# Expert gate rows spread over partitions by a transfer through DRAM instead of by matmul

## The edit

The spread matmuls and their ScalarE reads go. VectorE's gates stay float32 and are turned to eight rows by PE; ScalarE stores them, SP writes them to a DRAM buffer, and for each expert SP reads one row back to 128 partitions, into one of four SBUF slots (two of them new). "term" waits for that transfer. The "up" banks then serve only "up". SP's issues and GpSimd's copies become operations of their own in the merged order; the image loads become six operations of two transfers each. All entries of `TIMES` have new biases, some new durations, and the constants of the merge are new.

```diff
-        "moe": {... "gates": (2.548, 2.473, 7833.7), ... "spread": (0.331, 0.167, 1941.6), "spread_read": (0.497, 0.38, -2517.4), ...
+        "moe": {... "gates": (1.9, 1.85, 10094.3), ... "rows_out": (3.9, 0.5, 4000.2), "cb_load": (4.4, 0.5, -1008.6),
+            "x_load": (12.5, 2.52, 4630.5), "columns": (2.86, 2.8, 1865.4), ...
 def moe_ops(add, last, n, pixels):
     gate = add("pe", "gate", 0, last)
+    if n == 1:
+        images = [add("sp", "x_load", k, last) for k in range(len(PIECES) // 2)]
+        for b in range(NB):
+            pixels[b:] = [add("pool", "columns", b, images[-1])]
     ...
-            u = add("pe", "up", m, last, *bank_free())
+            u = add("pe", "up", m, last, *hid[-2:-1])
     ...
                 ct = add("act", "ct_read", 0, add("pe", "gateT", 0, parts))
+                ct = add("sp", "rows_out", 0, ct)
+                for k in range(SLOTS):
+                    cb.append(add("sp", "cb_load", k, ct))
-        c = add("pe", "spread", e, ct, *bank_free())
-        cb.append(add("act", "spread_read", e, c, *([term[e - 2]] if e >= 2 else [])))
-        ring.append(cb[-1])
+        if e + 1 >= 2 and e + SLOTS - 1 < E:
+            cb.append(add("sp", "cb_load", e + SLOTS - 1, term[e - 1]))
 ...
-YIELD = 0.085
-AHEAD = -69
-LOAD_COUNTS = 0.145
+YIELD = 0.226
+AHEAD = -14.8
+LOAD_COUNTS = 0
-ENGINES = ('pe', 'act', 'dve', 'pool')
+ENGINES = ('pe', 'act', 'dve', 'pool', 'sp')
 ...
+        gate_rows = nc.dram_tensor("gate_rows", [NG, E, NC], F32).ap()
-            G.cb = G.q
+            more = sb(f"gate_rows{t}", [D, SLOTS - 2, NC])
+            G.cb = [G.q[:, 0], G.q[:, 1], *(more[:, k] for k in range(SLOTS - 2))]
 ...
-                            pe.matmul(bank(G, r % 2), expertb[:, i, :], G.ct[:, :], start=True, stop=True)\
-                                .then_inc(S["up_psum"], 1)
 ...
-                                mm = pe.matmul(G.ps[:, 3, u * TT:(u + 1) * TT], G.cc[:, u, :],
-                                               identb[0:TT, 0:TT], start=True, stop=True)
+                                mm = pe.transpose(G.ps[0:E, 3, u * TT:(u + 1) * TT], G.lg[:, 2, u, :], ident[0:TT, 0:TT])
 ...
-                            act.activation(G.cb[:, i % 2, :], bank(G, r % 2), ACT.Copy).then_inc(S["up_read"], 1)
 ...
-                            link(dve.tensor_tensor(gt, c1, c2, ALU.add))
-                            p1, p2, p3 = (G.cc[:, :, 32 * k:32 * k + E] for k in range(3))
-                            link(dve.tensor_copy(p1, gt))
-                            link(dve.tensor_tensor(r2, gt, p1, ALU.subtract))
-                            dve.tensor_copy(p2, r2).then_inc(S["mid"], 1)
-                            dve.wait_ge(S["mid"], at["mid"] + 1)
-                            dve.tensor_tensor(p3, r2, p2, ALU.subtract).then_inc(S["parts"], 1)
+                            dve.tensor_tensor(gt, c1, c2, ALU.add).then_inc(S["parts"], 1)
 ...
+                        if op == "rows_out":
+                            sp.wait_ge(S["gateT"], at["gateT"] + 1)
+                            sp.dma_start(gate_rows[g], G.ct[:, :]).then_inc(S["gate_rows"], 16)
+                        elif op == "cb_load":
+                            sp.wait_ge(S["gate_rows"], at["gate_rows"] + 16)
+                            if i >= SLOTS:
+                                sp.wait_ge(S["term"], at["term"] + i - SLOTS + 1)
+                            sp.dma_start(G.cb[i % SLOTS], gate_rows[g, i:i + 1, :].to_broadcast([D, NC]))\
+                                .then_inc(S[f"cb_in{i % SLOTS}"], 16)
+                        elif op == "x_load":
+                            sp.wait_ge(S["h"], at["h"])
+                            load_images(sp, G, ..., PIECES[2 * i:2 * i + 2])
```

More of the change, by code:

```diff
@@ L41 @@
 LH = 4
+PIECES = [(b, half, c) for b in range(NB) for half in range(2) for c in range(CH)]
+SLOTS = 4
 TW = 3 * TT
@@ L67, in constants @@
     c["ones"] = np.ones((D, D), np.float32)
-    k = np.arange(D)
-    c["expert"] = np.stack([np.repeat(((k % 32 == e) & (k < 96))[:, None], D, 1) for e in range(E)], 1).astype(np.float32)
     c["mask_qk"] = np.stack([np.where(n > p + TT * t, -1e30, -n * lg * sqrt(D)) for t in range(2)], 1).astype(np.float32)
@@ L98 @@
 TIMES = {
[L99 to L138, removed]
@@ L139 @@
-    "tower_out": {"tower_out": (0.682, 0.622, 6866.4)},
+    "attn": {"av": (0.88, 0.81, -5544.2), "exp": (0.498, 0.381, 715.6), "o_sum": (0.373, 0.271, 488.5),
+        "o_read": (0.336, 0.216, -4641.1), "o_scale": (0.358, 0.272, -2081.2), "proj": (0.602, 0.429,
+        4592.7), "proj_add": (0.415, 0.331, 5490.5), "rsum": (0.771, 0.696, 7735.2), "st": (0.612,
+        0.543, -8252.1)},
+    "conv": {"conv": (2.817, 2.653, -6586.2), "zero": (0.127, 0.077, -785.7), "conv_h": (0.363, 0.303,
+        -1153.1)},
@@ new lines @@
+    "linear": {"av": (0.88, 0.81, 5375.3), "decay": (1.039, 0.963, -1402.1), "floor": (0.57, 0.486, -5899.6),
+        "k_scale": (0.57, 0.488, -5325.7), "norm": (0.831, 0.665, 3631), "o_read": (0.501, 0.401,
+        3995.1), "proj": (0.854, 0.69, -3106.6), "proj_add": (0.567, 0.507, -4281), "q_scale": (0.56,
+        0.5, -6718.4), "qk": (0.829, 0.665, -4484.7), "qk_square": (0.501, 0.381, -1300.2), "rnorm":
+        (1.19, 1.097, -1865.2), "st": (0.712, 0.742, 4941.4), "v": (1.037, 0.873, -6639.3), "v_read":
+        (0.597, 0.497, -896.4)},
@@ new lines @@
+    "ln_full": {"center": (0.905, 0.665, -4134.6), "center_read": (0.891, 0.778, -8123.3), "rstd": (1.081,
+        1.111, 2265.3), "scale": (0.566, 0.484, -1534.8), "stat": (0.829, 0.665, 7573.7)},
+    "ln_h": {"rstd": (0.751, 0.667, -1965.3), "scale": (0.36, 0.277, -1342.9), "square": (0.367, 0.259,
+        -906.2), "stat": (0.602, 0.432, 12499.8)},
+    "ln_z": {"rstd": (1.082, 0.994, -13202), "scale": (0.566, 0.506, 653.6), "square": (0.523, 0.423, 14640),
+        "stat": (0.829, 0.665, -4669)},
@@ new lines @@
+    "mlp": {"fc1": (0.5, 0.402, -1774), "fc2": (0.499, 0.338, 4208.6), "fc2_add": (0.42, 0.333, -16567),
+        "gelu": (0.584, 0.489, 14337.6)},
+    "moe": {"acc": (0.571, 0.488, 239.2), "ct_read": (0.49, 0.381, -6004.6), "down": (0.828, 0.665,
+        -23873.4), "gap_exp": (0.206, 0.112, 5886.2), "gate": (0.806, 0.662, 6625), "gateT": (0.505,
+        0.341, -9173.1), "gates": (1.9, 1.85, 10094.3), "hid_relu": (0.591, 0.474, 1378.8), "hid_tanh":
+        (0.591, 0.489, -2384.6), "rows_out": (3.9, 0.5, 4000.2), "cb_load": (4.4, 0.5, -1008.6),
+        "x_load": (12.5, 2.52, 4630.5), "columns": (2.86, 2.8, 1865.4), "term": (0.629, 0.538, -2174.8),
+        "top": (1.349, 1.379, -7192.5), "up": (0.828, 0.665, -6635.6)},
@@ new lines @@
+    "moe0_out": {"affine": (0.705, 0.608, 7146.5), "out_add": (0.571, 0.511, 5749.9), "rstd": (1.082, 1.112,
+        4061.3), "scale": (0.566, 0.506, 4589.3), "square": (0.532, 0.432, 12770.3), "stat": (0.933,
+        0.769, -416.8), "sum_z": (0.57, 0.51, 6979.5)},
+    "moe1_out": {"out_add": (0.57, 0.51, -17031.4), "out_read": (0.597, 0.497, -9707.8), "out_turn": (0.68,
+        0.517, 4826)},
+    "qkv": {"k_low": (0.627, 0.539, -16694.5), "k_read": (0.679, 0.564, -7187.2), "max": (0.968, 0.886,
+        -5554.7), "max_parts": (0.569, 0.401, -8024.3), "max_rows": (0.527, 0.364, 1619.1), "q_mask":
+        (0.67, 0.566, 571.1), "q_shift": (0.62, 0.537, -7515.6), "q_both": (0.629, 0.569, 4795.4), "qk":
+        (0.829, 0.665, 2067), "smax": (0.427, 0.356, 4611.7), "k_fix": (0.679, 0.659, -2274.9), "v":
+        (1.037, 0.967, 2422.8), "v_read": (0.636, 0.477, -6185)},
@@ new lines @@
+    "retention": {"av": (1.507, 1.345, -6699.3), "exp": (0.742, 0.642, -4301.2), "max": (0.56, 0.487, -14847.3),
+        "max_parts": (0.389, 0.329, -1198.6), "o_scale": (1.166, 1.094, 7284.4), "probsum": (1.505,
+        1.343, 5939), "q_read": (0.492, 0.381, -9318.5), "q_round": (0.367, 0.307, -6764.8), "qk":
+        (0.829, 0.665, -19035.3), "rsum": (1.018, 0.918, -13405.1), "smax": (0.51, 0.35, -15084.1),
+        "st": (1.463, 1.3, -1461.7), "v": (1.036, 0.873, -8104.5), "v_read": (0.597, 0.494, -3001)},
@@ L140 @@
+    "tower_out": {"tower_out": (0.682, 0.622, -6983.1)},
 }
@@ L161, in centered, with conv_ops @@
     return normalized(add, after, square=False)
-def conv_ops(add, last, n):
-    return [add("dve", "conv_h", b, add("pe", "conv", b, last)) for b in range(NB)]
+def conv_ops(add, last, pixels):
+    conv = [add("pe", "conv", b, last, *pixels[b:b + 1]) for b in range(NB)]
+    add("pool", "zero", 0, conv[-1])
+    return [add("dve", "conv_h", b, conv[b]) for b in range(NB)]
 def qkv_ops(add, last, n):
@@ L258, in linear_ops, with moe_ops @@
     return add("dve", "proj_add", 0, add("pe", "proj", 0, o))
-def moe_ops(add, last, n):
+def moe_ops(add, last, n, pixels):
     ft = F0 if n == 0 else F1
@@ L267, in moe_ops @@
     parts = add("dve", "gates", 0, eg)
-    ring, hid, down, term = [], [], [], []
-    def bank_free():
-        return ring[-2:-1]
+    hid, down, term = [], [], []
```

(128 more changed lines are left out.)

## What the kernel has to compute

```python
logits = jnp.einsum('bsh,he->bse', x, gate_w) + gate_b
topk_vals, topk_idx = jax.lax.top_k(logits, K)            # K = 2 of E = 8
topk_weights = jax.nn.softmax(topk_vals, axis=-1)
mask = jax.nn.one_hot(topk_idx, E, dtype=topk_weights.dtype)
weights = jnp.einsum('bske,bsk->bse', mask, topk_weights)
h = jax.nn.relu(jnp.einsum('bsh,ehf->bsef', x, w1) + b1)
expert_out = jnp.einsum('bsef,efh->bseh', h, w2) + b2
return jnp.einsum('bseh,bse->bsh', expert_out, weights)
```

## Baseline

| | |
|---|---|
| median of 3 runs | 6998.65 us (6995.78 to 7011.78) |
| profiled execution | 7017.05 us |
| its span | 7015.4 us |
| mean granted TensorE clock | 0.986 |
| PE busy | 6207.5 us, 88% |
| PE weight loads (PEld) | 3949.0 us, 56% |
| VectorE (DVE) | 3683.9 us, 53% |
| ScalarE (ACT) | 4982.5 us, 71% |
| GpSimd (POOL) | 550.1 us, 8% |
| DMA moved | 105.10 MB; main queue 10.5% of 16 engines' span |

### One profiled run, no edit

The page is one execution under the profiler, slowest core; times in us unless marked ns, Lnnn a source line. Parts: engine busy times, 40 slices in busy tenths (PEclk is TensorE's granted clock), DMA queues, the critical chain, the costliest instruction groups (busy, mean ns, idle before and its releaser), DMA issues. The chain is left out here.

```text
span 7015.4 us, 115421 instructions
## 1 busy us (share of the span) xinstructions
PE 6207.5 (88%) x41828; PEld 3949.0 (56%) x41828; DVE 3683.9 (53%) x8797; ACT 4982.5 (71%) x10490; POOL 550.1 (8%) x624
## 2 busy tenths in 40 slices
PE   7898988989889898898988989889898898989889
PEld 5555555555555555555555555555555555555554
DVE  5546365463654636456354463645636456363554
ACT  4867768587685866768668686776867768677685
POOL 1001010010100001000010000101001010010100
PEclk9999999999999999999989999999999999999999
DMA  3020020200102011020100201102010020200202
GB/s 97 1 28 2 3 28 1 30 1 9 21 1 30 1 14 17 1 30 1 20 12 1 30 1 14 17 1 30 1 20 11 1 30 1 28 2 1 30 1 30
DMA packets 115684, 105.10 MB, mean 15 GB/s; under 512 B 8004, under 2 KB 113616, under 8 KB 114480
## 3 DMA queue, kind: packets, MB, share of 16 engines
q1 hardware_dynamic: 102096, 91.13, 10.5%
q10 hardware_dynamic: 13024, 6.49, 0.4%
HBM read 91.10 MB, written 6.49 MB: 14 GB/s over the span
## 5 line engine op out<-in xcount | busy, mean ns | idle before, releaser
L1113 ACT ACTIVATE workB<-psB,vec 128x396 f32<-128x396 f32 x768 | 447.6, 589 | 327.9 <-PE psB L965 322.1
L1113 ACT ACTIVATE workA<-psA,vec 128x396 f32<-128x396 f32 x768 | 447.2, 590 | 317.8 <-PE psA L965 309.3
L988 PE MATMUL psA<-workA,w 128*128 128x396 f32 x1536 | 648.0, 507 | 0.0
L988 PE MATMUL psB<-workB,w 128*128 128x396 f32 x1536 | 641.3, 501 | 0.0
L1063 ACT ACTIVATE workB<-psB 99x396 f32<-99x396 f32 x1024 | 457.2, 504 | 75.5 <-PE psB L845 66.1
L1186 DVE TENSOR_REDUCE negmB<-psB 99x4 f32<-99x788 f32 x512 | 490.5, 970 | 35.9 <-PE psB L820 35.4
L1186 DVE TENSOR_REDUCE negmA<-psA 99x4 f32<-99x788 f32 x512 | 488.0, 969 | 4.5 <-PE psA L820 2.5
L1063 ACT ACTIVATE workA<-psA 99x396 f32<-99x396 f32 x1024 | 456.5, 503 | 39.7 <-PE psA L845 39.2
L965 PE MATMUL psA<-workA,w 128*128 128x396 f32 x1024 | 431.5, 505 | 31.2 <-ACT workA L1113 31.1
L965 PE MATMUL psB<-workB,w 128*128 128x396 f32 x1024 | 431.4, 505 | 26.4 <-ACT workB L1113 15.4
L988 PEld LDWEIGHTS psB<-workB,w 128*128 128x128 f32 x1536 | 288.5, 191 | 210.9 <-issue 19.9
(11 more groups left out here) (378 smaller groups left out, 13353.3 us busy)
## 6 DMA issues: line engine op xcount, KB each, us to landing
arenaA<-in_x SPq DMA_DIRECT2D x204, 189.0 KB, 10.1
arenaB<-in_x SPq DMA_DIRECT2D x204, 189.0 KB, 10.2
w<-in_m_w SPq DMA_DIRECT2D x2, 2048.0 KB, 15.3
out<-workB ACTq DMA_DIRECT2D x16, 198.0 KB
out<-workA ACTq DMA_DIRECT2D x16, 198.0 KB
w<-in_m_w SPq DMA_DIRECT2D x2, 1024.0 KB, 13.6
wqk<-in_w_qk SPq DMA_DIRECT2D x1, 1024.0 KB
fc<-in_w_fc SPq DMA_DIRECT2D x2, 512.0 KB
```

The costliest lines, as they stand in the source:

```text
L988: pe.matmul(bank(G, 2 + e % 2), w2[n][:, i, :], G.hid[:, i % 4, :], start=(f == 0), stop=(f == ft - 1)).then_inc(S["down"], 1)
L1113: act.activation(G.hid[:, i % 4, :], bank(G, r % 2), ACT.Gelu_apprx_tanh if n == 0 else ACT.Relu, bias=v("m0_b1" if n == 0 else "m1_b1", i ...
```

## Expected

Bound mainly by PE's build-time-fixed queue, now and then by a ScalarE read that a PSUM bank waits for. Gains of 85 and 64 us less 70 given back: 79 us below 6999, so 6920 us, range 6810 to 7050.

## Timing with the edit

The kernel now needs 1.3% less time.

The changed kernel took 6911.56 us (median, 6906.22 to 6929.95) beside 7003.76 us for the kernel before: a ratio of 0.9872, 95% interval 0.9855 to 0.9888, or 90 us less (1.28% of 7004). The profiled execution took 6908.62 us, its span 6906.9 us, its mean granted clock 0.987.

The account below looks back on a forecast made before the run.

Parts of the forecast that it names:

- PE's time for the matmuls: 512 one-pass spread matmuls leave PE, 169 us as recorded; about half counted because matmuls are pipelined: 85 us gained.
- ScalarE's relief: 512 reads of 0.50 us leave ScalarE, 256 us; a quarter credited to the end: 64 us gained.
- The credited mechanism: The removed reads shared the two "up" banks, so PE's bank waits fall too; part of the 64 us credit.
- The transfers: Two chained transfers between gates and first "term": 2 us net stall in each of 32 second stages, slightly less elsewhere, 70 us.
- The picture of the queue: Second expert stage: gate rows stand behind twelve image loads, so the first "term" comes some 20 us or more after stage begin.
- the condition that the prediction named: Second expert stage: PE's queue is right only if the merge put enough of the other group's work there; no size.
- The strongest way to slower: Image loads hold gate rows, stalling PE 8 us in 32 second stages: 256 against 149 gained, about 7105 us; slower overall 0.26.

## Review

### Why the prediction was nearly right, and which terms were not

**The main cause.** The forecast was 6920 us, 79 us less than before; the measured time is 6911.56 us, 90 us less. The cause is the work that left PE and ScalarE: 512 one-pass matmuls and 512 reads of their results. Left out of the kernel before, with its order kept and nothing in their place, they brought 67 us; put back into the changed kernel, they took 118 us, more than the whole gain. The two runs differ, and their traces say how: the work is worth more or less by the order around it. Left out, it leaves holes: PE's idle time rose by 8.8 us and the mean granted clock fell from 0.986 to 0.983. Put back, it stands where the order has no place for it, and the clock fell from 0.987 to 0.980.

That the sum came out so near is in part luck. It had 149 us gained and 70 given back; by the put-backs it was 118 gained, and 28 given back for all that was left of the change. An excess of 31 in the gain and one of 42 in the cost nearly cancel.

**PE's time for the matmuls, put at 85 us.** The size was right. From before to after, at nearly the same clock (0.986 and 0.987), PE's busy time fell by 89.8 us. Put back alone in the new order the matmuls took the kernel to 7001.21 us, 83 us more, give or take 16. In that profile PE is busy 135.9 us more and idle 25.5 us less, at a clock of 0.978, so a part was taken in by idle time and a part like it added by the lower clock. The matmuls are recorded at 0.33 us each, 169 us together, and counting about half was the right reading of pipelined matmuls. In the Trainium skill, the page "Trainium Kernel Development and Optimization", under "Performance Expectations", says that matmul busy time is a bad measure of the distance from the peak, because matmuls are pipelined; this trace agrees: 512 records of 0.33 us left, and the union of busy time shrank by 89.8 us.

**ScalarE's relief, put at 64 us.** The size came out, the way to it only in part. A quarter of the 256 us of reads was credited, with no row for the quarter; the 186 us that ScalarE idled before the reads show ScalarE waiting for PE, not PE waiting for a bank. With the reads put back alone the kernel took 6976.85 us, 55 us more, give or take 16. The credited mechanism was that PE waits less for the two "up" banks. PE's waits for ScalarE before the matmuls into those banks did fall, from 83.6 us before to 32.9 after (us in total, times, longest):

```profile
PE psB L965 <- ACT workB L1113: 41.4, 56, 2.4
PE psA L965 <- ACT workA L1113: 31.7, 33, 2.0
PE psB L965 <- ACT qB L1124: 10.5, 16, 0.7
...
PE psB L965 <- ACT workB L1104: 18.7, 32, 1.0
PE psA L965 <- ACT workA L1104: 14.2, 25, 0.8
```

But PE's idle time in all fell only by 18.7 us, as its waits for VectorE grew from 361.8 to 423.9 (sums of all rows of that view). With the reads put back PE idled 14.1 us more and the same 41316 matmuls took 63.7 us more, at a mean granted clock of 0.980 instead of 0.987. So in these two executions the time was lost to a lower clock more than to waits of PE. That put-back gives the reads no turn of their own in the banks, so what the turns were worth is not shown.

**The transfers, put at 70 us given back.** This is the term that was mis-sized, and it is the weakest step: 2 us of net stall was assumed in each of 32 second expert stages, 64 us, with no row to show it. Without the transfers and the waits for them the changed kernel had a ratio to the kernel before of 0.983 (6900.87 us on a chip where that takes 7020.58) instead of 0.9872, so they cost 29 us, give or take 19. The picture of the queue held: in a second expert stage the write of the gate rows, issued behind twelve image loads, took 9.05 us until the first row load could go, against 1.4 us in a first stage with no image loads ahead, and the first term came 27.8 us after the first image load (479.68 to 507.44). By the Trainium skill, "DMA: Bandwidth & Descriptors", section "Queues, rings and completion order", a ring of one DMA engine takes its descriptors in order, which fits this wait. But the stall hardly arises, because the merge has the other group's convolution and projections there: terms, the products of an expert's output and its gate row that VectorE forms, waited for a row four times in the whole span, 18.6 us. PE stopped for it only twice, 5.5 us each, in the last second stage of each of the two passes over the images, where the other group has nothing left to do. So the condition that the prediction named, enough of the other group's work in that place, is what decided. The trace shows these 11.0 us of the 29; the rest stays open.

**The order, which had no term.** The work left out of the old order brought 67 us; the changed kernel without its transfers is 119 us below the kernel before. The other 52 us, give or take 19, stand for the new merge together with VectorE's shorter gate arithmetic and the float32 transposes; no run separates these. The account is then 67 and 52 gained and 29 given back, 90 us. It holds for taking the work out first: by the put-backs the work is worth 118 us and everything else together costs 28, which leaves next to nothing for the order by itself. So the 52 us are best read as the closing of the holes that the work leaves, which is argued and not shown. Against the old order with the work left out, the changed kernel's PE idles 27.5 us less (789.2 against 816.7) and is busy 18.7 us less, at a mean clock of 0.987 instead of 0.983. That the merge matters was seen outright: with the old biases and constants and the same work the kernel took 7796.19 us, 11% more than before the change.

**The strongest way to slower, 7105 us, by stalls of 8 us in each second stage.** It did not come: the longest wait of a term for a row was 8.8 us, and there were four waits, not 32.

### What to carry to other kernels

A broadcast over partitions by matmul costs both PE and the engine that reads PSUM, at 0.33 and 0.50 us a row here; where the rows are known early enough (here the write went out 17 us before the first use) and the DMA queues are mostly idle (10.5% busy before), a transfer through DRAM takes that work off at a fraction of the price, 29 us against 118 here. Look at the places where no other work covers the transfer: here the only two stops of PE lay at the end of a pass. In an order fixed at build time, remake the order with the change: the old priorities on the new instructions cost far more here (some 870 us over the changed kernel, 0.1243 of 7004) than the change brings. A put-back came out high here and a leave-out low (118 and 67 us); run both before a share is named.

### What was not expected of the hardware

In the old-bias order, the changed kernel merged with the biases of the kernel before, the clock fell without a long stop. There 41316 matmuls took 6631.5 us at a mean granted clock of 0.912, against 6117.7 us at 0.987 in the new order, though PE's busy share differs only by four points (85% and 89%). The two levels are 1.2 and 2.4 GHz, and a clock of 0.62 over 20 us is a mix of them; in that stretch, from 2440 to 2460 us, PE did small matmuls with gaps of 0.23 to 2.12 us before them, and the longest gap in the 20 us ahead of it was 2.39 us. A lower busy share alone does not tell where the clock falls, as two stretches of the kernel after show:

```profile
3420.00:3440.00 20.00, 14.48 (x97) 7.71 (x96) 9.51 (x18) 7.83 (x15) 5.68 (x2) 1.00 0.24 72
...
3460.00:3480.00 20.00, 14.52 (x39) 7.93 (x38) 8.31 (x11) 5.56 (x10) 5.65 (x2) 0.83 0.42 100
```

Both have PE busy for 14.5 of 20 us, at a clock of 1.00 in one and 0.83 in the other. In the first the longest gap before a matmul is 2.58 us; the second holds the stop of 5.5 us in which PE waited for a term and its gate row, and the clock stood at 0.52 in the 5 us after it (3465 to 3470 us) and at 1.00 again in the next 5, so that stop cost some clock too. The Trainium skill, "TensorE: Matmul & The Clock Gate", section "Part 1: The HAM clock gate (the "warmup" mystery)", puts it that the default state is throttled and that activity releases the throttle; the trace agrees, in that the old-bias order, with 372 us more idle time, ran at the lower clock.

Row loads of 198 KB, each of which reads one row of DRAM for 128 partitions, landed in 3.5 us (median; 2.9 to 6.3), while image loads of 189 KB, issued twelve at a time, took 9.6 us (median from 3000 to 3440 us).
